# Attention over 1250 nodes: each tile's probabilities turned by one VectorE operation and sent by four DMAs

## What was changed

`SENDS` no longer equals `TG`: it is one part with all ten blocks of columns. `NS` is then 1, so `turn_blocks` runs once for a tile over 128 x 1280 in place of 128 x 768 and 128 x 512, and a tile is sent by four DMAs of 160 KB (two from each queue) in place of eight of 96 and 64 KB. One semaphore, `col_in[a][0]`, tells of the arrival, and both casts wait for it. `TG` stays as it was.

```diff
 TG = [(0, PT_SPLIT), (PT_SPLIT, NT)]
 NG = len(TG)
 
-SENDS = TG
+SENDS = [(0, NT)]
 NS = len(SENDS)
```

## The program it belongs to

```python
h = jnp.maximum(_layernorm(x), 0.0)                    # 1250 x 512
q, k, v = ((h @ W + b).reshape(n, 4, 512) for W, b in ...)
alpha = jnp.einsum('ehc,ehc->eh', q[dst], k[src]) / np.sqrt(512)
ex = jnp.exp(alpha - segment_max(alpha, dst)[dst])
attn = ex / segment_sum(ex, dst)[dst]
agg = segment_sum(attn[:, :, None] * v[src], dst).reshape(n, 2048)
x_attn = agg + h @ Wskip + bskip
z = x_attn @ Wlin + blin + x_attn[:, :512]
out = x + gamma * (z - mean(z)) / sqrt(var(z) + 1e-5) + beta
```

## The kernel as it stood

| what | value |
|---|---|
| time, median of 3 runs | 991.68 us (990.87 to 991.86) |
| profiled execution, its own time | 991.36 us |
| its span in the profile | 989.6 us |
| TensorE (PE) busy | 978.7 us, 99% |
| VectorE (DVE) busy | 617.0 us, 62% |
| ScalarE (ACT) busy | 326.7 us, 33% |
| L1315 transposes, 80 | 101.5 us together |
| L936 sends on each of SP and ScalarE's queue, 160 | median 2.4 us from issue to landing |
| granted TensorE clock | 0.999 of full speed |

### Its profile

The page is one execution under the profiler, slowest core; times in us unless marked ns, Lnnn a source line. Parts: engine busy times, 40 slices in busy tenths (PEclk is TensorE's granted clock), DMA queues, the critical chain, the costliest instruction groups (busy, mean ns, idle before and its releaser), DMA issues.

```text
span 989.6 us, 14619 instructions
## 1 busy us (share of the span) xinstructions
PE 978.7 (99%) x5017; PEld 816.2 (82%) x5017; DVE 617.0 (62%) x910; ACT 326.7 (33%) x475; POOL 86.6 (9%) x147
## 2 busy tenths in 40 slices
PE   9999999999999999999999999999999999999997
PEld 6888888888788888788888888888888888888886
DVE  6998988346466666573455656545555662566766
ACT  5455765223122222232222223222222332323342
POOL 3001110005000000010000001011000000050240
PEclk9999999999999999999999999999999999999999
DMA  9796743321244444331333234133233300523334
GB/s 317 245 335 193 239 151 122 112 98 67 86 147 141 137 150 157 112 111 53 96 105 105 84 101 153 42 90 102 86 85 99 105 0 0 180 81 105 105 99 136
DMA packets 79171, 122.03 MB, mean 123 GB/s; under 512 B 8416, under 2 KB 59866, under 8 KB 74519
## 3 DMA queue, kind: packets, MB, share of 16 engines
q1 hardware_dynamic: 54246, 98.20, 30.8%
q10 hardware_dynamic: 23184, 13.38, 5.0%
q0 software_dynamic: 1696, 9.90, 2.9%
HBM read 71.45 MB, written 23.78 MB: 96 GB/s over the span
## 4 chain that ended last, share of the span: by engine, by line
PE 95%; ACT 1%; DMA 1%; DVE 1%; SPq 1%; issue 1%; DVEq 0%; ACTq 0%
PE wps L89 17%; PE wps L90 17%; PE wps L91 17%; PE sps L90 9%; PE sps L91 9%; PE sps L89 9%; PE wbank L807 3%; PE prod L89 3%; PE prod L90 2%; PE prod L91 2%; PE bps L89 1%; PE bps L91 1%; PE bps L90 1%; DMA raw<-in_Wl 1%; PE sps L1149 0%
## 5 line engine op out<-in xcount | busy, mean ns | idle before, releaser
L90 PE MATMUL sps<-hT_lo,qt_hi 128*128 128x512 f32 (+1 forms) x480 | 168.7, 351 | 0.0
L91 PE MATMUL sps<-hT_hi,qt_lo 128*128 128x512 f32 (+1 forms) x480 | 168.4, 351 | 0.0
L89 PE MATMUL sps<-hT_hi,qt_hi 128*128 128x512 f32 (+1 forms) x480 | 168.1, 350 | 0.0
L89 PE MATMUL wps<-g_hi,pt_hi 128*128 128x512 f32 (+1 forms) x400 | 156.3, 391 | 0.9 <-DVE pt_lo L1331 0.9
L90 PE MATMUL wps<-g_lo,pt_hi 128*128 128x512 f32 (+1 forms) x400 | 156.2, 390 | 0.0
L91 PE MATMUL wps<-g_hi,pt_lo 128*128 128x512 f32 (+1 forms) x400 | 155.8, 389 | 0.0
L1303 DVE CUSTOM_DVE_ANT_0 sps<-sps,logs_in 128x1250 f32<-128x1250 f32 x40 | 58.7, 1468 | 110.4 <-PE sps L91 96.0
L1196 ACT CAST pt_hi<-by_col 128x768 fp32r<-128x768 f32 x80 | 57.8, 728 | 179.8 <-DMA by_col<-blocks 151.7
L1315 DVE STREAM_TRANSPOSE blocks<-probs 128x768 f32<-128x768 f32 x80 | 101.5, 1299 | 18.0 <-ACT probs L1181 18.0
L1331 DVE TENSOR_TENSOR pt_lo<-by_col,pt_hi 128x768 fp32r<-128x768 f32 x80 | 67.0, 838 | 72.6 <-ACT pt_hi L1196 72.0
L89 PEld LDWEIGHTS sps<-hT_hi,qt_hi 128*128 128x128 f32 x480 | 90.6, 189 | 14.1
(11 more groups left out here) (242 smaller groups left out, 1448.5 us busy)
## 6 DMA issues: line engine op xcount, KB each, us to landing
logs_in<-log_counts SPq DMA_DIRECT2D x40, 625.0 KB, 3.9
by_col<-blocks SPq DMA_DIRECT2D x80, 96.0 KB, 2.4
by_col<-blocks ACTq DMA_DIRECT2D x80, 96.0 KB, 2.7
log_counts<-logs_in SPq DMA_DIRECT2D x10, 625.0 KB, 3.1
log_counts<-log_round SPq DMA_DIRECT2D x26, 235.5 KB, 4.2
by_col<-blocks SPq DMA_DIRECT2D x80, 64.0 KB, 2.3
by_col<-blocks ACTq DMA_DIRECT2D x80, 64.0 KB, 2.3
raw<-in_Wv SPq DMA_DIRECT2D x4, 1024.0 KB, 9.0
```

The source lines that it names most:

```text
L89: nc.tensor.matmul(out, l_hi, r_hi, start=start, stop=False, skip_group_check=True)
L90: nc.tensor.matmul(out, l_hi, r_lo, start=False, stop=False, skip_group_check=True)
L91: return nc.tensor.matmul(out, l_lo, r_hi, start=False, stop=stop, skip_group_check=True)
```

## Expected

The prediction took TensorE to bound the kernel, its matmuls filling 99% of the span. About 3.0 us at heads' ends and 0.3 us at their starts made +3.3 us, so 994.9 us, range 992.8 to 996.2.

## Timing with the edit

The edit cost 1.8% of the run time.

| | before | changed |
|---|---|---|
| median | 991.27 us (4 runs) | 1009.14 us (4 runs, 1008.2 to 1011.17) |
| ratio | | 1.0183, 95% interval 1.0171 to 1.0195: slower, by a little under 2% |
| span of the profiled execution | 989.6 us | 1006.5 us |
| TensorE's waits on the split of probabilities | 0.9 us, once | 9.4 us, 7 times |
| granted TensorE clock, mean | 0.999 | 0.993 |

A forecast was written before the change was run, and what follows sets the result against it.

The forecast's parts named there:

- It loses 0.7 to 0.95 us at each head's end, because the split comes behind the whole turning: At heads' ends, the joined transpose starts VectorE's split 0.95 us later: 0.95 us lost in the first, about 0.7 in others.
- the 0.7 us: Loss at the second head's end: split 0.95 us later, slack 0.25 us; third and fourth heads alike within 0.1 us.
- the slack at the ends of the last three heads: Spare time between the split's end and TensorE's matmul on its data, read as 0.25 us in the second head.
- 0.1 us at each head's start: At each head's start, the seventh block's `split_g` comes behind the longer turning: some 0.1 us a head, 0.3 us in all.
- TensorE has over 2 us to spare in the middle of a head, which swallows a cast that starts 1.4 us later: Mid-head, over 2 us between a tile's split and its use absorbs the cast's 1.4 us delay, so nothing is lost.

## Looking back

### Why the prediction had the direction and missed the size

The forecast was 994.9 us (992.8 to 996.2), slower by 3.3 us; the kernel went from 991.27 to 1009.14 us, slower by 17.9.

**The main cause is the joined send.** With the sends alone joined and the turning left in two parts, the kernel took 1010.25 us against 990.89. With the turning alone joined it took 998.82 us. The four larger sends start only when all ten blocks are turned, take 3.4 us each from issue to landing in place of 2.4, and both casts wait for all of them: from the start of turning to the first cast it took 7.08 us in place of 5.08. No run took the later start, the longer landing and the common wait apart. The two losses, 19.4 and 7.9 us, don't add up; the likely reason is that a tile that is sent whole gains nothing from being turned in parts.

**"It loses 0.7 to 0.95 us at each head's end, because the split comes behind the whole turning": right, as one term.** With each tile turned by one transpose but sent in two parts as before, and with no wait for a landing at a head's end, TensorE's stall at the end of the first head grew by 1.03 us (0.95 forecast); the third head's end took 0.94 us more (0.7 forecast, and 0.2 for an exponential that started late). That kernel took 6.6 us more than the one before: the rest was again late exponentials and a fallen clock. One transpose of 128x1280 took 2.45 us (2.5 forecast). That the 0.7 us came out so well is partly luck: the slack at the ends of the last three heads was 0.35 to 0.4 us, not 0.25, and an `apply` behind a stall took 0.12 us longer than one without, which the sum did not have.

**"0.1 us at each head's start": less than that.** In the second head the five blocks of `g` took 13.65 us in place of 13.62.

**"TensorE has over 2 us to spare in the middle of a head, which swallows a cast that starts 1.4 us later": the step that failed first.** The cast started 2.0 us later, and the spare time was measured on the wrong engine. In the second and third head the step held: their middles took 102.1 us as before. In the first head VectorE does split, masking of the next tile's logarithms and maxima in order, and the maxima start the next tile's chain. Those steps, the exponential, the turning, the send and the cast closed into a loop of 14.04 us a tile, against TensorE's 13.61. Before, the loop had 1.71 us of VectorE's idle time in it. The middle of that head took 2.8 us more, and its last exponential came 1.7 us later against TensorE's work. With the masking (1.46 us) moved ahead of the split, into VectorE's wait for the cast, the middle took 102.29 us again (102.09 before) and the whole kernel 13.2 us more than before in place of 17.9.

**The wait for the landing at a head's end was left out.** The code has it: before the last tile is turned, VectorE waits until the tile before it has landed, since both use `blocks`. It cost nothing before, because the first part had landed when the exponential was done. Now it waits for all of the tile: the transpose started 1.6, 0.75 and 0.3 us later behind the exponential in the second, third and fourth head. With the last tile turned into another, idle tile, which removes this wait, the kernel took 13.3 us more than before in place of 17.9; a part of that gain is the clock, which in the profiled execution fell in the first head alone.

**The clock was left out.** Three of the four stalls were followed by a few microseconds at 1.2 GHz; the `apply` behind them took 8.5 to 8.6 us in place of the 6.95 behind a stall without a fall, some 4.8 us in all. With six matmuls in the stall the clock stayed at 2.4 GHz in the second and fourth head, and the kernel took 15.2 us more than before in place of 17.9. The Trainium skill, TensorE: Matmul & The Clock Gate, section "What's actually happening", says that the array's clock is gated to half, 1.2 GHz, unless recent activity releases it; the granted clock of 0.50 to 0.58 behind the stalls agrees.

The account of the changed kernel's trace, in us: the split behind the whole turning 3.0 (0.95, 0.7, 0.7 and 0.6); the wait for the landing 2.7; exponentials that started late against TensorE, in the first and fourth head, 2.8; the loop in the middle of the first head 2.8; a second stall in the third head, where the last tile's send took until 6.8 us after its issue, 1.0; the clock 4.8. That is 17.1, and the spans differ by 16.9; 0.7 us more in the middle of the fourth head and 0.9 us less ahead of the first `apply` nearly cancel. The loop in the first head, the longer waits for the landing and stalls behind a head's last send also stand in the trace of the kernel with the sends alone joined. Waits for the landing and late exponentials stand in that of the joined turning too, but smaller: 7.9 us in all, with the first term and one fall of the clock. In the fourth head, 0.9 us of the late exponential is a small VectorE subtraction that took 1.18 us in place of 0.24 and ended 0.02 us after a GpSimd operation that ran beside it. That GpSimd held it is likely from the traces, and no run without that operation shows it.

The Trainium skill, Perfetto Trace Analysis, section "DMA Optimizations", says that splitting DMAs may let some start sooner and finish the task sooner where the DMA engines are generally idle. The trace agrees: all queues together took 39% of the 16 engines' span before and 38% after, the ScalarE queue, which carries half of these sends, 5.0% and 4.1%, and the fewer, larger DMAs finished the tile later.

### What to carry to other kernels

Price a merged transfer by when its first consumer can start, not by issues or packets saved; then follow every engine that works in order behind that consumer, and look for a loop whose length passes the bounding engine's period. Spare time of the bounding engine says nothing on the spare time of the engine that feeds the next round. Look through the code for waits that cost nothing now because the thing has long happened: a later landing wakes them. And a stall of about 2 us in front of TensorE can cost nearly as much again through its clock.

### What the runs showed of the hardware that I had not expected

The clock fell after much shorter stalls than I had thought of. Over the traces of the changed kernel and of the six experiments, it fell behind stalls of 1.74, 1.79, 1.89, 1.92, 1.96, 2.01, 2.06, 2.22, 2.40, 2.44, 3.37, 3.47 and 3.57 us, and stayed behind those of 1.55 us and less, and behind one of 2.04 us. So its cost (1.5 to 1.7 us each time here) is not the same from run to run near 2 us; that this makes the wide spread of the kernel with one transpose, sends in two parts and no wait for a landing (995.78 to 1001.02 us) is likely, but was not shown.

Issues have a price where they all come behind one transpose: in that same kernel, ScalarE issued its four sends of a tile in a row only when the whole tile was turned. At one head's end they held it for 3.90 us, and its next exponential came 1.3 us later than before.

Work on GpSimd goes with a longer VectorE operation beside it. In the eight traces, the subtraction of 128x1 ahead of the exponential began 32 times in the fourth head while a GpSimd operation with two inputs of 128x512 ran. Each time it ended 0.01 to 0.03 us after that operation and took 0.23 to 1.23 us, in place of 0.16.
